# Storing the next image's rows before a phase's last unit, and two tiles of samples in turn

**Profile.** The page is one execution under the profiler, slowest core; times in us unless marked ns, Lnnn a source line. Parts: engine busy times, 40 slices in busy tenths (PEclk is TensorE's granted clock), DMA queues, the critical chain, the costliest instruction groups (busy, mean ns, idle before and its releaser), DMA issues. The chain is left out here.

```text
span 13709.7 us, 156799 instructions
## 1 busy us (share of the span) xinstructions
PE 10202.0 (74%) x53635; PEld 6110.5 (45%) x53635; DVE 9819.6 (72%) x8962; ACT 2474.2 (18%) x5377; POOL 9893.7 (72%) x10419
## 2 busy tenths in 40 slices
PE   5666666666777777787787787777777777777779
PEld 3333333333444444444444444444444444444447
DVE  6666666666777777777777777777777777777765
ACT  2111111111121111111111111111111111111124
POOL 5777777777777777777777777777777777777740
PEclk8888888888888888888888888888888888888889
DMA  6444444444444444444444444444433433333321
GB/s 207 137 139 138 142 139 137 139 134 124 134 132 131 133 131 133 131 132 131 127 131 133 131 133 131 134 131 133 129 118 119 122 118 122 119 121 119 122 80 44
DMA packets 1048590, 1761.23 MB, mean 128 GB/s; under 512 B 425040, under 2 KB 687536, under 8 KB 1048368
## 3 DMA queue, kind: packets, MB, share of 16 engines
q0 software_dynamic: 500352, 1369.06, 32.8%
q1 hardware_dynamic: 466480, 324.39, 8.3%
q10 hardware_dynamic: 81664, 66.54, 1.5%
HBM read 1569.15 MB, written 190.05 MB: 128 GB/s over the span
## 5 line engine op out<-in xcount | busy, mean ns | idle before, releaser
L609 POOL DMA_INDIRECT b_room<-table,b_idx x10368 | 9849.3, 950 | 3240.1 <-issue 3239.2
L1146 DVE TENSOR_REDUCE b_samp<-b_room 128x1152 f32<-128x4608 f32 x576 | 4658.3, 8087 | 658.6 <-PE b_ptr L839 607.2
L855 PE MATMUL b_pcv<-b_room,held_wf 128*64 128x380 f32 (+1 forms) x28416 | 4505.7, 478 | 0.0
L1141 DVE TENSOR_TENSOR b_room<-b_room,b_pwt 128x4608 f32<-128x4608 f32 x576 | 2852.1, 4952 | 1303.3 <-DMA b_room<-table,b_idx 1234.9
L839 PE MATMUL b_ptr<-held_ident,b_samp 128*128 128x128 f32 x5184 | 1153.6, 374 | 3320.2 <-DVE b_samp L1146 3251.8
L855 PEld LDWEIGHTS b_pcv<-b_room,held_wf 128*64 128x64 f32 x28416 | 2004.5, 137 | 2477.0 <-issue 2476.6
L839 PEld LDWEIGHTS b_ptr<-held_ident,b_samp 128*128 128x128 f32 x5184 | 785.1, 187 | 3721.2 <-issue 1982.6
L630 ACT ACTIVATE b_room<-b_ptr 128x384 f32<-128x384 f32 x1728 | 820.9, 489 | 8071.7 <-PE b_ptr L839 8021.4
L849 PE MATMUL b_pcv<-b_room,held_wf 128*128 128x380 f32 (+2 forms) x3552 | 1208.1, 496 | 35.4 <-DVE b_x L1155 17.8
L1184 DVE TENSOR_SCALAR b_side<-b_side,held_cw 128x192 f32<-128x192 f32 x576 | 191.5, 333 | 1173.9 <-ACT b_side L651 1169.3
L849 PEld LDWEIGHTS b_pcv<-b_room,held_wf 128*128 128x128 f32 x3552 | 689.1, 199 | 471.8 <-issue 64.7
(11 more groups left out here) (133 smaller groups left out, 5167.3 us busy)
## 6 DMA issues: line engine op xcount, KB each, us to landing
b_room<-table,b_idx POOLq DMA_INDIRECT x10368
b_ywin<-y_t SPq DMA_DIRECT2D x96, 576.0 KB
table<-b_yp SPq DMA_DIRECT2D x576, 96.0 KB
b_side<-x_t SPq DMA_DIRECT2D x281, 192.0 KB, 2.9
b_xres<-x_t SPq DMA_DIRECT2D x192, 192.0 KB
x_t<-b_x SPq DMA_DIRECT2D x192, 192.0 KB
b_xx<-x_t SPq DMA_DIRECT2D x144, 192.0 KB
y_t<-b_ych ACTq DMA_DIRECT2D x144, 192.0 KB, 2.4
```

Of the source, the lines that this page charges most:

```text
L609: pool.indirect_dma_start(out=corners[q][:, t, :], out_offset=None, in_=rows, in_offset=bass.IndirectOffsetOnAxis(ap=idx[g][:, q, t:t + 1] ...
L855: mm = pe.matmul(dst[h * CG:(h + 1) * CG, :, cols], held.wf[:, g, 4 * h + j, 3 * dy + dx, :], src, start=False, stop=a == len(order) - 1 a ...
L1141: dve.tensor_tensor(v, v, bc(wt[g][:, q, :, :, :].rearrange("p t x y -> p (t x y)").unsqueeze(2), [P, 4 * SLOTS, CG]), ALU.mult).then_inc( ...
L1146: dve.tensor_reduce(samp[:], corners[q].rearrange("p t (k c) -> p t c k", k=4), AXIS.X, ALU.add).then_inc(s_samp[g][q], 1)
```

**Timings so far.**

| What | Value |
| --- | --- |
| median of the runs | 13,719.2 us |
| the profiled execution's own time | 13,711.36 us |
| its span in the trace | 13,709.7 us |
| GpSimd busy | 9,893.7 us (72%) |
| VectorE busy | 9,819.6 us (72%) |
| TensorE busy | 10,202.0 us (74%) |
| ScalarE busy | 2,474.2 us (18%) |
| gathers, line 609 | 10,368, 950 ns each, idle before them 3,240.1 us |
| sums into `samp`, line 1146 | 576, 8,087 ns each, idle before them 658.6 us |
| weighting, line 1141 | 576, 4,952 ns each, idle before them 1,303.3 us |

**Task.**

```python
# layer 0
y = conv1x1(group_norm(x), w_init) + b_init
for g in range(4):                       # four groups of 64 channels
    offsets = conv3x3(y_g, w_off) + b_off            # 9 taps, (x, y)
    sampled = bilinear(y_g, grid + tap + offsets)    # 4 corners each: a gather
    h = depthwise3x3(sampled, w_dw) + b_dw
    out_g = pointwise(h, w_pw) + b_pw
x1 = x + concat(out_g)
# layer 1, over each image's 9216 pixels as one row
xb, z = split(group_norm(x1) @ W_in.T)
u = silu(conv_causal_4_taps(xb) + conv_b)
x2 = x1 + ((4 * u) * silu(z)) @ W_out.T
```

**Patch.** Five of the engines' programs move together. In a phase that makes rows of the next image, VectorE does the `yp` addition after the phase's second unit (number 1) and ahead of its last (number 2) and of the residual; TensorE makes the products ahead of turning unit 1, ScalarE evicts `ych` ahead of keeping unit 1, and SyncE issues the table's stores ahead of the residual's transfers. `samp` becomes two tiles used in turn: the second is a view of `spare`, which is declared earlier, and the sum of a unit waits for the turning of the unit before the last one.

```diff
-        samp = sb("samp", [P, SLOTS, CG])
+        spare = sb("spare", [P, PAIR])
+        samp = [sb("samp", [P, SLOTS, CG]), spare[:, 0:SLOTS * CG].rearrange("p (t c) -> p t c", t=SLOTS)]
...
@@ SyncE, phase
                     if before:
                         sp.wait_ge(s_ops, START + c)
                         sp.dma_start(xr, x1_rows[:, :, ds(b - 1, 1), ds(W + w * CHUNK, CHUNK)]
                                      .rearrange("p c b n -> p c (b n)")).then_inc(s_xr, 16)
+                    if after:
+                        sp.wait_ge(s_yp, START + a + 1)
+                        for q in range(CROWS):
+                            rows = ds((CROWS * w + q) * W, W)
+                            src = yp[0:W, q, :].rearrange("p (g c) -> p g c", g=GROUPS)
+                            for half in halves(tables[b + 1]):
+                                sp.dma_start(half[rows, :, :], src).then_inc(s_table, 16)
                     if first:
                         sp.wait_ge(s_res, START + SUMS * b)
...
-                    if after:
-                        sp.wait_ge(s_yp, START + a + 1)
-                        for q in range(CROWS):
-                            rows = ds((CROWS * w + q) * W, W)
-                            src = yp[0:W, q, :].rearrange("p (g c) -> p g c", g=GROUPS)
-                            for half in halves(tables[b + 1]):
-                                sp.dma_start(half[rows, :, :], src).then_inc(s_table, 16)
@@ ScalarE, phase
                     keep(n, g, 0)
                     if before and not first:
                         output(c - 1, CROWS * (w - 1) + (b - 1) * H)
-                    keep(n, g, 1)
                     if after:
                         act.wait_ge(s_yc, START + a + 1)
...
+                    keep(n, g, 1)
                     if ahead:
@@ TensorE, turn_samples
-                                          samp[:, t:t + 2, :].rearrange("p s c -> p (s c)"), held.ident[:])
+                                          samp[(PT * g + q) % 2][:, t:t + 2, :].rearrange("p s c -> p (s c)"), held.ident[:])
@@ TensorE, phase
-                    turn_samples(n, g, 1)
                     if after:
                         make_y(a, c, before)
+                    turn_samples(n, g, 1)
@@ VectorE, interpolate
-                k = 3 * u_ - 1
+                k = 3 * (u_ - 1) - 1
                 dve.wait_ge(s_tr[k % 2], START + BANKS * n + k // 2 + 1)
-                dve.tensor_reduce(samp[:], corners[q].rearrange("p t (k c) -> p t c k", k=4), AXIS.X, ALU.add
+                dve.tensor_reduce(samp[u_ % 2][:], corners[q].rearrange("p t (k c) -> p t c k", k=4), AXIS.X, ALU.add
@@ VectorE, phase
                     interpolate(n, g, 1)
-                    interpolate(n, g, 2)
-                    if not first:
-                        residual(1 - g, 2 * (i if g else i - 1), SUMS * b + w - 1)
                     if after:
                         dve.wait_ge(s_yq, START + a + 1)
                         dve.wait_ge(s_table, START + 16 * TSTORES * a)
                         dve.tensor_tensor(yp[0:W, :, :], po[0:W, :].rearrange("p (q c) -> p q c", q=CROWS),
                                           bc(held.brow[0:W, :].unsqueeze(1), [W, CROWS, C]), ALU.add).then_inc(s_yp, 1)
+                    interpolate(n, g, 2)
+                    if not first:
+                        residual(1 - g, 2 * (i if g else i - 1), SUMS * b + w - 1)
```

More of the change, by code:

```diff
@@ L57 @@
 RING = 6
+PAIR = XRUN * GROUPS * TROW
 EPS = 1e-5
@@ L233, in phase_main @@
         by_step = whole.rearrange("p c (a r x j) -> p r c j a x", a=QUARTERS, r=QROWS, j=XRUN)
-        PAIR = XRUN * GROUPS * TROW
-        spare = sb("spare", [P, PAIR])
         at = PT * SLOTS * RUN + KT * WIN
@@ L244, in phase_main @@
         xs = [side[:, k * CT * BLK:(k + 1) * CT * BLK].rearrange("p (c n) -> p c n", c=CT) for k in range(2)]
-        nat_x = [(xx if k == 2 else samp[:].rearrange("p s c -> p (s c)"))[:, 0:CT * n * W]
+        nat_x = [(xx if k == 2 else samp[0][:].rearrange("p s c -> p (s c)"))[:, 0:CT * n * W]
                  .rearrange("p (c n) -> p c n", c=CT) for k, (_, n) in enumerate(NAT)]
```

**After the run.** Run time stayed within half a per cent, down by 0.31%.

The changed kernel takes 13,679.42 us (median of 8 runs, 13,677.06 to 13,682.41), the kernel before 13,720.74 us in the same comparison: a ratio of 0.9969, with a 95% interval of 0.996 to 0.9977. The median of before is over 8 runs, two of which were disturbed (22,692 and 26,486 us) and are left out of the ratio; without them it is 13,719.0 us, and the change takes 39.6 us off.

What follows compares the result with a forecast made beforehand. The prediction took GpSimd's row of gathers to bound the kernel; 16 to 20 us back at each of three changes of image, about 56 us off 13,719, gave 13,663 us, between 13,640 and 13,712.

Steps and rivals of the forecast that it cites:

- GpSimd's gathers bound the kernel, and VectorE's wait for its one tile of samples is off the path: From 4000 to 6500 us: GpSimd issues gathers back to back; VectorE's 123.9 us of waiting for its tile costs nothing.
- Three changes of image cost some 70 us: Between images: gathers wait until the next image's last rows are stored, about 23.5 us at each change, three times.
- 3 to 7 us of each stop stay, because TensorE's products come late: At each change of image: the store needs TensorE's late products, so only 16 to 20 us come back.
- 18 gathers, 22.5 us, left to issue: At a phase's end: rows go out one unit earlier, while GpSimd still has 18 gathers (22.5 us) to issue.
- The sum took all 56 us as gain: Three changes of image: 16 to 20 us back at each, about 56 us in all, giving 13,663 us.
- Way to the other side: TensorE's products, needed earlier, lengthen 144 phases by 209 us: Before each phase's last unit: late products add 1.45 us to each of 144 phases, giving 13,872 us; slower had 0.09.

**Why the prediction was right, and which term was off.**

The main cause is this: GpSimd issues 10,368 gathers back to back and sets the pace, and it stood still only where it waited for the next image's last rows to be stored, three times, 67.4 us in the trace. Making and storing those rows one unit (128 pixels, 18 gathers) earlier cut its stops to 25.5 us, and the time fell by 39.6 us, from 13,719.0 to 13,679.4 us. With the new order in the last phase of each image alone, and nothing else changed, the kernel took 13,674.0 us, so the gain lies in these three phases.

- **GpSimd's gathers bound the kernel, and VectorE's wait for its one tile of samples is off the path.** Right. With two tiles and the old order the kernel took 13,719.6 us beside 13,718.7 us before; the 607 us that VectorE no longer waited for the tile came back as 557 us of longer waiting for gathers.
- **Three changes of image cost some 70 us.** Right: 23.9, 21.7 and 21.8 us, where the forecast took the first one's 23.5 us three times.
- **3 to 7 us of each stop stay, because TensorE's products come late.** Right in size in two cases, 5.7 and 6.1 us, but the products are only part of it. In these the addition waited 3.2 and 3.4 us for them; without that wait some 2.6 us of each stop would still be there (an estimate: 5.7 less 3.2, 6.1 less 3.4), for behind it come the addition, 2.0 us of issuing the stores and 2.8 us to the next gather. At the first change of image nothing stayed: the addition started 7.7 us before GpSimd's last gather ended and waited for no products. (TensorE has no layer 1 work of an earlier image there; that this is the reason is read from the code and was not tried.) The forecast had 18 gathers, 22.5 us, left to issue when the rows go out. The traces show less, because the mixing and the sum of the unit before come first: when that sum ended, 7.7 us of gathers were left at the first change and 3.0 us at the second. All the same, 55.6 us came back at the changes of image where 56 were forecast.
- **The sum took all 56 us as gain.** This term was mis-sized. 13.7 us were lost again as new stops of GpSimd, 90 to 145 us behind each change of image, each ended by VectorE's sum of a unit; with them the forecast's sum gives 13,677 us. With the wait between images taken away altogether (all images gathering from the first one's table) the kernel took 13,675.9 us and GpSimd stopped 27.6 us for VectorE's sums: so VectorE is late there without any wait for rows, the long stop had hidden it, and taking the whole wait away gains hardly more than the change did. What makes VectorE late is read from the trace and was not tried by itself: what it does at the end of an image (the last rows, the statistics, the next image's coefficients), and then a wait for ScalarE. The timeline of VectorE after the first change of image, in the changed kernel:

```profile
3413.95 8.23 DVE L1147 TENSOR_REDUCE b_samp<-b_room 128x1152 f32<-128x4608 f32 x1
...
3431.89 0.62 DVE L1156 SCALAR_TENSOR_TENSOR b_x<-b_pcv,held_bout,b_xres 128x384 f32<-128x384 f32 x1 [9.70 <-PE b_pcv L856]
...
3438.33 0.32 DVE L1170 SCALAR_TENSOR_TENSOR b_x<-b_pcv,held_bout,b_xres 128x96 f32<-128x96 f32 x1 [5.05 <-PE b_pcv L856]
...
3444.53 0.32 DVE L1170 SCALAR_TENSOR_TENSOR b_x<-b_pcv,held_bout,b_xres 128x96 f32<-128x96 f32 x1 [3.96 <-PE b_pcv L856]
...
3449.74 5.34 DVE L103 BATCH_NORM_AGGREGATE b_mv<-b_side 128x2 f32<-128x288 f32 x4
...
3458.37 4.96 DVE L1142 TENSOR_TENSOR b_room<-b_room,b_pwt 128x4608 f32<-128x4608 f32 x1 [0.72 <-DVE b_side L1317]
...
3477.01 7.95 DVE L1147 TENSOR_REDUCE b_samp<-b_room 128x1152 f32<-128x4608 f32 x1
...
3498.17 0.67 DVE L1185 TENSOR_SCALAR b_side<-b_side,held_cw 128x192 f32<-128x192 f32 x2 [13.21 <-ACT b_side L652]
...
3514.42 8.27 DVE L1147 TENSOR_REDUCE b_spare<-b_room 128x1152 f32<-128x4608 f32 x1
```

Between the sum that ended at 3422.18 and the weighting that starts at 3458.37 VectorE sums no unit for 36 us, half of it in three waits for TensorE's convolutions. Its gathers had landed (that weighting waited 0.7 us, and not for them). Behind the sum that ends at 3484.96 it waits another 13.2 us for ScalarE's layer 1 data, a wait that it has in other phases too. The sum that ends at 3522.69 is the one for which the gather at 3523.51 had waited 4.7 us.

- **Way to the other side: TensorE's products, needed earlier, lengthen 144 phases by 209 us.** The wait came, its cost did not. The `yp` addition now waits for the products in 94 phases, 258.6 us in all, but GpSimd issued the same 1,359 gathers between 300 and 2000 us and 1,990 for 1,991 between 4000 and 6500 us. VectorE had the time to spare: with two tiles of samples and the old order it waited 1,791.8 us for gathers, in the changed kernel 1,369.6 us.

**What to carry to other kernels.**

Where one engine issues work back to back, look for the few places where its row breaks, and price these: 67 us of stops were worth more here than 607 us of waiting on an engine that has slack. Work that the next stage waits for belongs where the bounding engine still has work to issue, in the last round above all; the other rounds need not be touched. Before all of a stop is counted as gain, ask who used it to catch up: a run with the wait removed, on data that are there already, shows how much of it can be had.

**What the runs showed of the hardware.**

The gathers are not all equally long, and their length goes with what VectorE does beside them. In the changed kernel's trace from 4000 to 6500 us each gather was set beside the VectorE instructions that it overlapped most. Beside a sum (line 1147, 728 gathers), a weighting (line 1142, some 450) or while VectorE mostly stood still (some 470) one takes 0.948 us. Beside the multiply-adds of the taps (line 1190, 140 gathers) it takes 0.986 us, beside the gating (line 1198, 37) 1.028 us, and beside the products of the corner weights (line 1119, 24) 1.010 us. These three lines read two operands from SBUF; the sum reads one, and the weighting has its second operand in PSUM. The kernel before shows the same (0.947 against 0.996, 1.029 and 1.008 us). But two operands in SBUF do not suffice: beside the short comparison at line 1110 (24 gathers), which has two as well, a gather took 0.948 us. Three rows of the changed kernel's timeline:

```profile
6603.08 0.95 POOL L610 DMA_INDIRECT b_room<-table,b_idx  x1 [0.30 <-issue]
...
6604.34 1.04 POOL L610 DMA_INDIRECT b_room<-table,b_idx  x1 [0.30 <-issue]
...
6604.47 2.06 DVE L1190 SCALAR_TENSOR_TENSOR b_side<-b_side,held_cw 128x192 f32<-128x192 f32 x6
```

The gather at 6603.08 ended before the multiply-adds began, the one at 6604.34 ran into them. The Trainium skill, in "Advanced Engine Details and Errata", section "GPSIMD Details", says that GpSimd shares a read and a write interface with VectorE and conflicts with VectorE instructions that have two SBUF inputs; the three longer means agree with that, the one at line 1110 does not show it. The longer gathers are worth about 10 us in these 2,500 us (140 x 0.038 + 37 x 0.080 + 24 x 0.062), in both kernels alike, and no run here tried to take them away.
